# Second expert weights resident, table columns side by side, and a new order of the scratch rows

**Profile.** How to read it: one execution, slowest core, us unless ns; L and a number is a source line. 1 busy time by engine, 2 the same in 40 slices (tenths; PEclk the granted TensorE clock), 3 DMA queues, 4 the chain that set the end, 5 groups by cost and what they waited for, 6 DMA issues and landing times.

```text
span 104.1 us, 2379 instructions
## 1 busy us (share of the span) xinstructions
PE 88.5 (85%) x673; PEld 78.8 (76%) x673; DVE 56.3 (54%) x208; ACT 48.2 (46%) x113; POOL 50.9 (49%) x84
## 2 busy tenths in 40 slices
PE   3998897799986998999999999999999999795000
PEld 3996695597732975659999999999999999494000
DVE  0296633985879893415258854644556464202561
ACT  0524727778258015531557566576374636600000
POOL 6857000232028577777777775464374646550000
PEclk9999999999999999995799999999999999999955
DMA  1935000003300197899999999898971010002953
GB/s 28 296 91 201 0 6 0 0 3 104 97 0 0 31 268 257 326 313 403 390 389 378 375 391 352 324 293 310 316 250 45 22 50 24 0 7 58 283 163 101
DMA packets 11342, 18.08 MB, mean 174 GB/s; under 512 B 1567, under 2 KB 7714, under 8 KB 11330
## 3 DMA queue, kind: packets, MB, share of 16 engines
q1 hardware_dynamic: 7904, 14.71, 41.6%
q0 software_dynamic: 1280, 2.17, 6.0%
q10 hardware_dynamic: 2146, 1.05, 3.6%
HBM read 15.83 MB, written 2.56 MB: 177 GB/s over the span
## 4 chain that ended last, share of the span: by engine, by line
PE 65%; DMA 12%; DVE 10%; ACT 4%; issue 3%; POOL 2%; ACTq 1%; POOLq 1%; DVEq 0%
PE bank L477 21%; PE bank L465 20%; PE bank L303 8%; DMA xg<-x2n_scratch,token_row 5%; DMA y_pairs<-y_scratch 4%; PE bank L448 3%; PE bank L298 3%; DMA y_scratch<-y_sb,block_row 2%; PE bank L324 2%; PE bank L440 2%; PE bank L335 2%; PE bank L400 2%; DVE top_idx L693 1%; DVE at_row L758 1%; ACT probsT L509 1%
## 5 line engine op out<-in xcount | busy, mean ns | idle before, releaser
L924 POOL DMA_INDIRECT y_scratch<-y_sb,block_row x23 | 22.6, 984 | 15.3 <-ACT y_sb L590 12.2
L465 PE MATMUL bank<-xgT,w 128*128 x184 | 25.1, 281 | 0.0
L477 PE MATMUL bank<-w,h 128*128 128x128 f32 x184 | 24.9, 282 | 0.0
L465 PEld LDWEIGHTS bank<-xgT,w 128*128 128x128 f32 x184 | 23.3, 197 | 1.1 <-issue 1.0
L825 DVE TENSOR_TENSOR h_pre<-bank,small 128x512 f32<-128x512 f32 x23 | 15.9, 691 | 14.3 <-PE bank L465 13.7
L477 PEld LDWEIGHTS bank<-w,h 128*128 128x128 f32 x184 | 23.1, 198 | 0.0
L586 ACT ACTIVATE h<-h_pre 128x512 f32<-128x512 f32 x23 | 14.5, 630 | 12.5 <-DVE h_pre L825 12.3
L918 POOL DMA_INDIRECT xg<-x2n_scratch,token_row x16 | 15.3, 956 | 5.4 <-issue 4.3
L303 PE MATMUL bank<-ident 128*128 128x128 f32 x66 | 10.9, 326 | 1.6 <-POOL ident L867 1.6
L303 PEld LDWEIGHTS bank<-ident 128*128 128x128 f32 x66 | 10.2, 238 | 1.6 <-POOL ident L867 1.6
L832 DVE TENSOR_TENSOR y_sb<-bank,bias_rows 128x128 f32<-128x128 f32 x23 | 6.7, 292 | 7.9 <-PE bank L477 7.7
(11 more groups left out here) (141 smaller groups left out, 102.5 us busy)
## 6 DMA issues: line engine op xcount, KB each, us to landing
w<-in_w_all SPq DMA_DIRECT2D x23, 512.0 KB, 6.0
ctx_sb<-in_ctx_in ACTq DMA_DIRECT2D x2, 256.0 KB, 4.4
x_sb<-in_x SPq DMA_DIRECT2D x2, 256.0 KB, 4.3
shared_w<-in_w_all SPq DMA_DIRECT2D x1, 512.0 KB, 3.3
y_pairs<-y_scratch SPq DMA_DIRECT2D x4, 128.0 KB, 3.3
y_pairs<-y_scratch ACTq DMA_DIRECT2D x4, 128.0 KB, 4.0
out<-res SPq DMA_DIRECT2D x4, 128.0 KB, 2.0
y_scratch<-y_sb,block_row POOLq DMA_INDIRECT x23
```

Of the source, the lines that this page charges most:

```text
L465: last = nc.tensor.matmul(ps_f[j % 2][:, c * P:(c + 1) * P], w[:, j % WEIGHTS, c * P:(c + 1) * P], xgT[:, bass.ds(first[j], P)], start=Tru ...
L477: last = nc.tensor.matmul(ps_y[j % 2], h[:, j % 3, c * P:(c + 1) * P], w[:, j % WEIGHTS, HID + c * D:HID + (c + 1) * D], start=(c == 0), s ...
L924: nc.gpsimd.indirect_dma_start(out=y_dram[:, :], out_offset=bass.IndirectOffsetOnAxis(ap=block_row[:, j:j + 1].bitcast(U32), axis=0), in_= ...
```

**Old kernel.**

| | before |
|---|---|
| median of the runs | 106.16 us |
| the profiled execution's own time | 105.99 us |
| its span in the trace | 104.1 us |
| TensorE (PE) busy | 88.5 us, 85% |
| VectorE busy | 56.3 us, 54% |
| ScalarE busy | 48.2 us, 46% |
| GpSimd busy | 50.9 us, 49% |
| moved by DMA | 18.08 MB, mean 174 GB/s |

**Reference program.**

```python
x = x + tanh(g_xattn[0]) * xattn(layernorm(x), ctx, ctx, masks)      # 8 x 128 tokens, 128 wide
xf = layernorm(x).reshape(1024, 128)
shared = gelu(xf @ Wfc_s + bfc_s) @ Wproj_s + bproj_s                # 128 -> 512 -> 128
topk_p, topk_i = top_k(softmax(xf @ Wr), 2)                          # gate: topk_p over their sum
for e in range(8):
    h = gelu(xf @ Wfc[e] + bfc[e]) @ Wproj[e] + bproj[e]
    routed = routed + h * gate[:, e:e + 1]
x = x + tanh(g_ffn[0]) * (shared + routed)
```

**Modification.** All eight experts' second weights are loaded once, early, into one tile, and the second product picks its columns with an offset from a register; each block loads first weights alone. The operand of the second table is laid out with the columns of one product side by side. The scratch of the tokens and that of the results get the partition as the outer index, so that a partition's eight tokens and its sixteen result rows lie together; the codes that give the row numbers follow.

```diff
-        block_code = sb("block_code", [P, CODES, BLOCKS, PAIRS], BF16)
+        block_code = sb("block_code", [P, PAIRS, CODES, BLOCKS], BF16)
+        w_offset = sb("w_offset", [P, 1], I32)
-        w = sb("w", [P, WEIGHTS, WIDTH])
+        w = sb("w", [P, WEIGHTS, HID])
+        w_second = sb("w_second", [P, E * HID])
             sp.dma_start(shared_w[:, :], w_all[0, :, :]).then_inc(shared_w_in, 16)
+            for e in range(E):
+                sp.dma_start(w_second[:, e * HID:(e + 1) * HID], w_all[1 + e, :, HID:]).then_inc(w_second_in, 16)
-                sp.dma_start(x2n_dram[a * P:b * P, :].rearrange("(b p) d -> p b d", p=P), x2n[:, a:b, :]).then_inc(x2n_stored, 16)
+                sp.dma_start(x2n_dram.rearrange("(p b) d -> p b d", b=B)[:, a:b, :], x2n[:, a:b, :]).then_inc(x2n_stored, 16)
-                at_least(sp, y_ps, j - WEIGHTS + 1)
-                sp.dma_start(w[:, j % WEIGHTS, :], w_all[bass.ds(row, 1), :, :].rearrange("e p n -> p (e n)")).then_inc(w_in[j % WEIGHTS], 16)
+                at_least(sp, f_ps, j - WEIGHTS + 1)
+                sp.dma_start(w[:, j % WEIGHTS, :], w_all[bass.ds(row, 1), :, 0:HID].rearrange("e p n -> p (e n)")).then_inc(w_in[j % WEIGHTS], 16)
# on both queues that read the results back
-            rows = y_dram.rearrange("(k b p) d -> k p b d", k=K, b=B)
+            rows = y_dram.rearrange("(p k b) d -> k p b d", k=K, b=B)
# TensorE
-                        last = nc.tensor.matmul(ps_block_table, at_place[:, q, :, j % 4], block_code[:, :, :, j],
+                        last = nc.tensor.matmul(ps_block_table, at_place[:, q, :, j % 4], block_code[:, j, :, :],
-            def first_slot_loaded(j):
+            def place_loaded(j):
                 first[j] = nc.tensor.value_load(begin[j:j + 1, 0:1], min_val=0, max_val=SLOTS)
+                weights[j] = nc.tensor.value_load(w_offset[j:j + 1, 0:1], min_val=0, max_val=(E - 1) * HID)
+                if j == 0:
+                    pe.wait_ge(w_second_in, 16 * E)
                 for c in range(C):
                     last = nc.tensor.matmul(ps_y[j % 2], h[:, j % 3, c * P:(c + 1) * P],
-                                            w[:, j % WEIGHTS, HID + c * D:HID + (c + 1) * D], start=(c == 0), stop=(c == C - 1))
+                                            w_second[:, bass.ds(weights[j] + c * D, D)], start=(c == 0), stop=(c == C - 1))
# VectorE
+            nc.vector.tensor_scalar(w_offset[:, :], expert_of[:, :], float(E - 1), float(HID), ALU.min, ALU.mult)
-                nc.vector.tensor_tensor(block_code[:, i, :, :], at_block[:, :, :], per_block(pair_codes[:, i, :]), ALU.mult)
+                nc.vector.tensor_tensor(block_code[:, :, i, :].rearrange("p j t -> p t j"), at_block[:, :, :], per_block(pair_codes[:, i, :]), ALU.mult)
# GpSimd
-            nc.gpsimd.iota(token_codes[:, :], pattern=[[0, K], [P, B]], base=0, channel_multiplier=1, allow_small_or_imprecise_dtypes=True)
-            nc.gpsimd.iota(pair_codes[:, 0, :], pattern=[[P, PAIRS]], base=-SLOTS, channel_multiplier=0, allow_small_or_imprecise_dtypes=True)
+            nc.gpsimd.iota(token_codes[:, :], pattern=[[0, K], [1, B]], base=0, channel_multiplier=B, allow_small_or_imprecise_dtypes=True)
+            nc.gpsimd.iota(pair_codes[:, 0, :], pattern=[[0, PAIRS]], base=-SLOTS, channel_multiplier=PAIRS, allow_small_or_imprecise_dtypes=True)
```

More of the change, by code:

```diff
@@ L208, in flamingo_gated_moe @@
         w_in = [sem(f"w_in{i}") for i in range(WEIGHTS)]
+        w_second_in = sem("w_second_in")
         x2n_stored = sem("x2n_stored")
@@ L447, in block_rows @@
                     for j in range(4 * q, 4 * q + 4):
-                        last = nc.tensor.matmul(ps_block_table, at_place[:, q, :, j % 4], block_code[:, :, :, j],
+                        last = nc.tensor.matmul(ps_block_table, at_place[:, q, :, j % 4], block_code[:, j, :, :],
                                                 start=(j == 0), stop=(j == PAIRS - 1))
                 last.then_inc(block_table_ps, 1)
-            first = {}
-            def first_slot_loaded(j):
+            first, weights = {}, {}
+            def place_loaded(j):
                 first[j] = nc.tensor.value_load(begin[j:j + 1, 0:1], min_val=0, max_val=SLOTS)
+                weights[j] = nc.tensor.value_load(w_offset[j:j + 1, 0:1], min_val=0, max_val=(E - 1) * HID)
             def first_product(j):
@@ L468, in first_product @@
                 if j + 1 < BLOCKS:
-                    first_slot_loaded(j + 1)
+                    place_loaded(j + 1)
             def second_product(j):
@@ L477, in second_product @@
                     last = nc.tensor.matmul(ps_y[j % 2], h[:, j % 3, c * P:(c + 1) * P],
-                                            w[:, j % WEIGHTS, HID + c * D:HID + (c + 1) * D], start=(c == 0), stop=(c == C - 1))
+                                            w_second[:, bass.ds(weights[j] + c * D, D)], start=(c == 0), stop=(c == C - 1))
                 last.then_inc(y_ps, 1)
             pe.wait_ge(offsets_ready, 1)
-            first_slot_loaded(0)
+            place_loaded(0)
             tokens_in(0)
@@ L883, in _ @@
                            allow_small_or_imprecise_dtypes=True)
-            nc.gpsimd.iota(token_codes[:, :], pattern=[[0, K], [P, B]], base=0, channel_multiplier=1, allow_small_or_imprecise_dtypes=True)
-            nc.gpsimd.iota(pair_codes[:, 0, :], pattern=[[P, PAIRS]], base=-SLOTS, channel_multiplier=0, allow_small_or_imprecise_dtypes=True)
+            nc.gpsimd.iota(token_codes[:, :], pattern=[[0, K], [1, B]], base=0, channel_multiplier=B, allow_small_or_imprecise_dtypes=True)
+            nc.gpsimd.iota(pair_codes[:, 0, :], pattern=[[0, PAIRS]], base=-SLOTS, channel_multiplier=PAIRS, allow_small_or_imprecise_dtypes=True)
             nc.gpsimd.memset(xgT[:, SLOTS:], 0.0)
-            chain(nc.gpsimd.iota(pair_codes[:, 1, :], pattern=[[0, PAIRS]], base=0, channel_multiplier=1,
+            chain(nc.gpsimd.iota(pair_codes[:, 1, :], pattern=[[1, PAIRS]], base=0, channel_multiplier=0,
                                  allow_small_or_imprecise_dtypes=True))
```

**After the run.** The edit cost 8.8% of the run time.

The changed kernel took 115.5 us, the median of four runs (114.5 to 117.2), against 106.1 us before: 1.088 times as long, with a 95% interval of 1.077 to 1.100. Medians here are of all executions, while ratios and their intervals use, of each kernel, only the executions within 1.5% of its fastest, so a ratio can differ from the quotient of two medians.

A forecast was written before the change was run, and what follows sets the result against it. The prediction took the kernel as bound by TensorE from 48.7 to 89.6 us. Gains of 2.0 (table), 0.9 (clock), 0.4 (gather) and 0.7 (result read) less 0.1 us made 3.9 us: 102.2 us, range 100.2 to 105.0 us.

The forecast's parts named there:

- The step that failed: In the block loop: reading second weights from a register's address should cost nothing, as first products already do so at 0.89 us.
- a stage where TensorE had no gap: From 48.7 to 89.6 us: the chain of waits holds only first and second products, each 0.89 us, with no gap.
- The slow end: Second register load and address sums not hiding: 0.3 us in each of 23 blocks, 109 us; chance of slower 0.07.
- The strided writes: Writing the second table's operands: perhaps 0.8 us more on VectorE, off the path.
- The table's gain: Ahead of the loop: 16 table products with columns side by side fall from 3.52 to 1.4 us, 2.0 us gone.
- The clock: After the table: even chance that the granted clock's fall, costing 1.8 us, disappears; 0.9 us gained.
- The small terms: Second gather 0.4 us sooner, result read 0.7 us shorter, one more small instruction 0.1 us on the path.
- The read of the results: Behind the loop: runs twice as long take 0.7 us off the 4.6 us of that DMA on the chain.
- Gathers: Ahead of the loop: with half the weight traffic the second gather, 5.2 us on the chain, lands 0.4 us sooner.
- the tail: Behind the last products: result rows read back in longer runs, 0.7 us gained.

**Why the prediction was wrong.**

**The step that failed** was that reading the second weights from a register's address costs nothing, because the first products read a register's place too and take the same 0.89 us. The equality was true and did not bear on it: the four first products of a block share one register value, made once ahead of them, while the four second products need one sum each, between the products, and a second register load for each block. The main cause of the slower kernel is this register work in TensorE's instruction stream. With fixed second addresses, everything else as changed, the kernel took 107.35 us instead of 115.5 us; with the register work alone put into the kernel before, it took 114.3 us instead of 105.55 us. With the load kept and no sums the kernel took 111.2 us, with the load and one sum 111.7 us: the load costs 3.9 us, the first sum 0.5 us, which is within the spread of the executions, and the three sums between products 3.8 us. By blocks it is not so even: where a transpose of gathered tokens follows, the load alone brings a block from 1.90 to 2.30 us of the 2.35 us in the changed kernel; in the last blocks, which have none, load and first sum leave it at 1.8 us, and the three sums make it 2.2 us.

**Why it shows in a stage where TensorE had no gap.** The second products' groups in the profile after have idle time ended by "issue", 3.0 us ahead of their weight loads, and on the chain they stretch from 0.89 us to 1.15 us: the array waits for its own instruction stream. A block with a transpose went from 1.90 to 2.35 us. The Trainium skill's page "Perfetto Trace Analysis", section Sequencer Loop, says that the sequencer pushes engine instructions into a queue but carries out control instructions itself; these traces agree: the kernel before, given register instructions and nothing else, went from 1.79 to 2.22 us for a block without a transpose. That TensorE was fully busy before said nothing of how much room its stream had.

**The slow end was named and priced too low.** The prediction had as its strongest way to a slower end a register load and sums that do not hide, at 0.3 us a block, 6.9 us in all, less gains of 3.9 us: 109 us, with a chance of 0.07 for any slower end. The mechanism was right; it measured 0.4 us a block and 8.2 us in all. The larger part of what is missing to 115.5 us is that no gain was left to set against it: the loop was entered 1.4 us later after the first gather, its first three products took 1.1 us more at the lower clock than before (5.3 us against 4.2 us), and only the stretch behind the last product got shorter, by 1.2 us.

**The strided writes were sized wrong and put off the path.** They were to cost VectorE 0.8 us beside the path. They took 8.4 us where they had taken 1.45 us, and TensorE waited 2.1 us ahead of the table and 1.0 us after it for what follows them. Written in the order of the output they took 3.7 us, and that edit alone brought the kernel from 115.5 to 109.35 us: 3.8 us by an earlier loop and most of the rest by the clock, which did not fall ahead of the loop in its trace.

**The table's gain was forecast rightly**, if a little small, and it was lost ahead of the table: 3.52 us became 1.49 us in the changed kernel, and 0.86 us on the chain (3.36 us before) where TensorE had not waited and the clock held, against 1.4 us forecast, but in the changed kernel they started 2.2 us later after the first gather (10.7 us against 8.5 us). The strided read was the reason for their time: with columns 32 bytes apart a product took about 210 ns (3.36 us on the chain for 16), side by side 54 ns, both at a granted clock of 1.00. The same holds for VectorE: one of its five operations took 0.34 us with neighbours, 0.8 us reading 32 bytes apart, and 2.0 us writing 230 bytes apart. The Trainium skill's page "Advanced Engine Details and Errata", section SBUF Cachelines, says that accesses which fall into a different 16-byte line each time pay a penalty; the traces agree, with the times just given, though no run shows that this is their reason.

**The clock** was given an even chance to stay up, for 0.9 us, half of 1.8 us. That 1.8 us mixed two views, the timeline's 1.69 and 1.91 us and the chain's 0.89 us; on the chain the first three products took 1.51, 1.71 and 0.99 us, 1.5 us over three at 0.89 us (so the chain did not hold products of 0.89 us alone there; it also holds transposes of 0.11 us). The clock fell to 0.50 in the changed kernel, after TensorE had waited for VectorE, and stayed at 1.00 in the loop of the kernel with fixed second addresses and the operand written in the order of its output. A wait ahead of the table came before a fall as the slow columns had done. Neither decides it alone: three of 14 executions of the kernel before, slow columns and all, had a mean clock of 0.975 to 0.978 and took 103.5 to 103.7 us, which suggests that it did not fall in them.

**The small terms came out near the forecast, and not all for the reason given.** The read of the results on the chain fell from 4.6 to 3.9 us, the 0.7 us forecast for longer runs of rows. But with the old order of the rows and the register work alone it took 4.26 us, and in the six kernels with the new order 3.67 to 4.14 us; no run undid that order alone, so its share is not shown. Gathers landed in a median of 4.0 us instead of 5.9 us (5.9 us also in the kernel before with the register work), and the wait for one left the chain; whether half the weight traffic or the new order of the token rows did it was not tried. With both costs taken out (fixed second addresses, so that the output uses other experts' weights, and the operand written in output order) the kernel took 100.2 us against 105.8 us before, and 102.2 us had been forecast: by its trace the table gave 2.5 us for 2.0 us, the loop at full clock 1.6 us for 0.9 us, the gathers 0.7 us for 0.4 us, and the tail 0.7 us for 0.7 us. Against the executions of the kernel before at like clock (103.5 to 103.7 us) the gain is 3.4 us and not 5.6 us.

**What to carry to other kernels.**

An address that comes from a register is not free on an engine that has no gap: count the register instructions that each block adds to that engine's stream, and where they stand. Here one value shared by several instructions, made ahead of them, was nearly free; a sum ahead of each one was not, and the load hid only in blocks without a transpose. Full use of an engine's array does not show how much room its instruction stream has. When a layout is turned so that its reader gets neighbours, cost the writer with the stride it gets, and follow what waits for the writer: a pause of TensorE there was paid twice here, in the wait and in the lower clock after it.

**What the runs showed of the hardware.**

- A VectorE multiplication of 368 bf16 elements in a partition took 0.34 us with neighbours, 0.8 us with one operand read 32 bytes apart, and 2.0 us with the result written 230 bytes apart, all while GpSimd issued gathers.
- While the writes 230 bytes apart ran, GpSimd needed 1.3 to 1.6 us to issue a gather instead of 0.95 us, so the two slowed together. The Trainium skill's page "SBUF — State Buffer", section Who interferes with whom, says that a VectorE instruction with two SBUF inputs contends with a GpSimd one that reads SBUF. The traces agree in part at most: in the kernel before, a gather was issued beside the same five operations, also with two SBUF inputs, in 0.94 us. No run here takes the stride and the gathers apart.
- A second register load in each block of TensorE's stream cost 0.4 us in the mean of ten blocks where a transpose stood behind it (2.30 us instead of 1.90 us) and nothing in the last blocks, without one (1.78 us instead of 1.79 us). What of this is the load itself and what the wait that the next register instruction carries was not tried.
